# A recommendation tower on eight cores: copies selected one step later, the fourth one in its own chunk

### Which function is being tuned?

```python
def cin_layer(h0, h, W):
    return einsum('bid,bjd,ijk->bkd', h0, h, W.reshape(F0, Fi, K))
e = stack([tbl_f[ids[:, f]] for f in range(39)], axis=1)     # 2048 x 39 x 32
conv1 = cin_layer(e, e, W1)                                  # K = 128
hidden1, final1 = conv1[:, :64], conv1[:, 64:]
conv2 = cin_layer(e, hidden1, W2)                            # K = 128
z = sum(concat([final1, conv2], axis=1), axis=2)
h = relu(concat([z, dense_ctx], axis=1) @ W_top1 + b_top1)
h = relu(h @ W_top2 + b_top2)
y = h @ W_top3
```

### Which lines change?

The selection of the next chunk's first three copies stands behind steps 4, 5 and 6 (before: all four behind steps 3, 4, 5, 6; in the first chunk behind 5, 6, 6 instead of 5, 5, 6, 6). The fourth copy is selected behind step 0 of its own chunk, and ScalarE moves it out first in that chunk. `prepare` for the next chunk stands one step later on VectorE (behind step 3's product, except in the first chunk). The second part of the second group's copy on ScalarE stands behind the first copy-out instead of the second.

```diff
--- before.py
+++ after.py
@@ -131,8 +131,9 @@
 SPREADS_BEFORE = list(itertools.accumulate([0] + [len(g) - 1 for g in GROUPS]))
 
 
-SELECT_AFTER = [[5, 5, 6, 6]] + [[3, 4, 5, 6]] * (CHUNKS - 1)
-PREPARE_AT = [4] + [2] * (CHUNKS - 1)
+
+SELECT_AFTER = [[5, 6, 6]] + [[4, 5, 6]] * (CHUNKS - 1)
+PREPARE_AT = [4] + [3] * (CHUNKS - 1)
 GRAM_STEPS = [1, 3, 6]
 SPREAD_AT = 5
 WARM_SECOND = 8
@@ -553,12 +554,12 @@
             for chunk in range(CHUNKS):
                 for t in range(STEPS):
                     hidden_step(chunk, t)
-                    if chunk == 0 and t == 0:
-                        select_copy(0, LAST_COPY)
+                    if t == 0:
+                        select_copy(chunk, LAST_COPY)
                     if chunk == 0 and t == LOOK_UP_AT:
                         look_up(1)
                     if chunk < CHUNKS - 1:
-                        for u in range(COPIES):
+                        for u in range(LAST_COPY):
                             if SELECT_AFTER[chunk][u] == t:
                                 if chunk == u == 0:
                                     pe.wait_ge(copied, COPIES)
@@ -674,11 +675,13 @@
 
 
                 for t in range(STEPS):
+                    if chunk and t == 0:
+                        copy_out(chunk, LAST_COPY)
                     if chunk < CHUNKS - 1:
-                        for u in range(COPIES):
+                        for u in range(LAST_COPY):
                             if SELECT_AFTER[chunk][u] == t:
                                 copy_out(chunk + 1, u)
-                        if chunk and t == SELECT_AFTER[chunk][1]:
+                        if chunk and t == SELECT_AFTER[chunk][0]:
                             gram_copy(chunk - 1, 1, (1,))
                     if chunk and t in GRAM_STEPS[0:len(GROUPS[chunk - 1])]:
                         j = GRAM_STEPS.index(t)
```

### Where does the old version spend its time?

One profiled execution on the slowest core, in us unless ns is written; L12 is line 12 of the kernel. 1 busy time (PEld: TensorE's weight loads), 2 busy tenths in 40 slices (PEclk: granted clock), 3 DMA queues, 4 the chain that ended last, 5 costly groups with the idle time before them and its releaser, 6 DMA issues.

```text
span 173.3 us, 3561 instructions; the slowest of 8 cores (167.9 to 173.3 us)
## 1 busy us (share of the span) xinstructions
PE 134.6 (78%) x1512; PEld 76.2 (44%) x1512; DVE 105.8 (61%) x174; ACT 92.3 (53%) x180; POOL 77.4 (45%) x68
## 2 busy tenths in 40 slices
PE   0949277495368978991598974967999999999995
PEld 0409133282112442350362522612544377779993
DVE  1299793976368496970948938346995973036031
ACT  5455155010354467973169870558697974937020
POOL 2885655867557585856758576580000000000000
PEclk9999969879567899998589996599999999999999
DMA  4910100000000000000000000000980000000000
GB/s 67 304 41 8 18 5 11 12 9 11 8 15 4 11 11 8 11 11 15 7 9 11 8 11 11 11 10 5 322 327 13 0 6 0 2 4 0 0 4 0
DMA packets 3109, 5.81 MB, mean 34 GB/s; under 512 B 1282, under 2 KB 2579, under 8 KB 2836
## 3 DMA queue, kind: packets, MB, share of 16 engines
q1 hardware_dynamic: 1044, 4.52, 8.4%
q0 software_dynamic: 2048, 1.05, 4.1%
HBM read 5.57 MB, written 0.00 MB: 32 GB/s over the span
## 4 chain that ended last, share of the span: by engine, by line
POOL 30%; PE 27%; DMA 21%; issue 10%; ACT 4%; DVE 4%; another core or an unknown queue 2%; DVEq 0%
POOL emb_main L362 30%; DMA emb_main<-in_main_table,rows_main 20%; PE psum L443 7%; PE psum L466 5%; PE psum L419 5%; ACT arena L607 3%; PE psum L503 2%; DVE blocks L748 2%; PE psum L469 2%; PE psum L393 1%; PE psum L485 1%; PE psum L484 1%; DMA ids<-in_ids 1%; PE psum L412 1%
## 5 line engine op out<-in xcount | busy, mean ns | idle before, releaser
L362 POOL DMA_INDIRECT emb_main<-in_main_table,rows_main x64 | 77.2, 1206 | 39.8 <-DMA emb_main<-in_main_table,rows_main 24.0
L748 DVE TENSOR_TENSOR blocks<-copies 128x768 f32<-128x768 f32 (+1 forms) x84 | 67.8, 862 | 27.2 <-PE psum L419 14.3
L419 PE MATMUL psum<-blocks,w_pairs 128*32 128x384 f32 (+1 forms) x576 | 51.3, 479 | 1.4 <-DVE blocks L748 0.8
L595 ACT ACTIVATE copies<-psum 128x1536 f32<-128x1536 f32 (+1 forms) x24 | 31.2, 1309 | 34.0 <-PE psum L393 25.9
L607 ACT ACTIVATE arena<-psum 32x240 f32<-32x240 f32 (+5 forms) x116 | 36.0, 310 | 16.7 <-PE psum L443 15.4
L419 PEld LDWEIGHTS psum<-blocks,w_pairs 128*32 128x32 f32 x576 | 16.6, 114 | 26.0 <-issue 21.9
L393 PE MATMUL psum<-emb_main,select 32*128 32x384 bf16 (+1 forms) x96 | 8.6, 349 | 22.9 <-DVE last_main L711 11.8
L443 PE MATMUL psum<-xdiag,turned 128*103 128x156 f32 x128 | 22.5, 332 | 0.5 <-issue 0.3
L443 PEld LDWEIGHTS psum<-xdiag,turned 128*103 128x103 f32 x128 | 19.6, 191 | 6.5 <-issue 5.6
L393 PEld LDWEIGHTS psum<-emb_main,select 32*128 32x128 bf16 x96 | 2.6, 93 | 37.1 <-issue 21.7
L632 ACT ACTIVATE xdiag<-turned 32x468 f32<-32x468 f32 (+1 forms) x24 | 13.3, 554 | 0.3
(11 more groups left out here) (49 smaller groups left out, 86.3 us busy)
## 6 DMA issues: line engine op xcount, KB each, us to landing
weights<-in_finals SPq DMA_DIRECT2D x1, 1728.0 KB, 9.4
weights<-in_layers SPq DMA_DIRECT2D x1, 1028.0 KB, 11.9
emb_main<-in_main_table,rows_main POOLq DMA_INDIRECT x64
arena<-in_rest_tables SPq DMA_DIRECT2D x1, 896.0 KB, 5.9
select<-in_selections SPq DMA_DIRECT2D x1, 256.0 KB
w_pairs<-in_pairs SPq DMA_DIRECT2D x1, 224.0 KB
blocks<-in_pairs SPq DMA_DIRECT2D x1, 224.0 KB
ids<-in_ids SPq DMA_DIRECT2D x1, 36.5 KB, 1.7
```

Source lines behind the costliest of these rows:

```text
L362: pool.indirect_dma_start(out=emb_main[:, at * D:(at + 1) * D], out_offset=None, in_=main_table, in_offset=bass.IndirectOffsetOnAxis(ap=ro ...
L419: mm = nc.tensor.matmul(hidden[32 * q:32 * q + 32, half, 0:width], w_pairs[:, t, half * HALF_HID:(half + 1) * HALF_HID], block_of[:, q * w ...
L595: nc.scalar.activation(copy_of(chunk, u).rearrange("p (q n) -> p q n", q=Q), selection_banks(n)[:, :, 0:PLACES[chunk] * D], ACT.Copy).then ...
L748: op = nc.vector.tensor_tensor(blocks[:, (n - 1) % RING, cols], copy_of(chunk, u)[:, cols], copy_of(chunk, v)[:, cols], ALU.mult)
```

### How fast was the old version?

| | before |
|---|---|
| time, median of 3 runs | 173.9 us (173.83 to 175.38) |
| the profiled execution: its own time | 175.1 us |
| its span on the slowest core (core 5) | 173.3 us |
| spans of the eight cores | 167.9 to 173.3 us |
| TensorE busy, of the slowest core's span | 134.6 us (78%) |
| VectorE | 105.8 us (61%) |
| ScalarE | 92.3 us (53%) |
| GpSimd | 77.4 us (45%) |
| chain that ended last, by engine | GpSimd 30%, TensorE 27%, DMA 21%, issue 10%, ScalarE 4%, VectorE 4% |

### What did the forecast say?

Gathers were taken to bound the kernel up to chunk five, TensorE the last chunk. A gain of 2 to 3 us against a loss of 3 to 3.5 us was netted at +0.5 us: 174.4 us, range 171.2 to 176.8.

### Did it help?

The edit cost 1.4% of the run time.

| | before | after |
|---|---|---|
| time, median of 20 runs each | 174.54 us | 179.45 us |
| ratio (95% interval) | | 1.0136 (1.0087 to 1.0185) |
| the profiled execution: its own time | 175.1 us | 183.95 us |
| its span on the slowest core (core 5 in both) | 173.3 us | 182.1 us |
| spans of cores 0 to 3 | 167.9 to 169.4 us | 170.7 to 173.3 us |

A forecast was written before the change was run, and what follows sets the result against it.

The forecast's parts named there:

- the fourth below: Chunks five and six: the group comes about 1 us later, and the last chunk takes the fourth selection, about 0.6 us.
- the gathers set the pace up to the fifth chunk: Chunks one to five: embeddings land about 22 us apart, the fifth's at 104.83 us; the change acts only after that.
- chunk five begins 2 to 3 us earlier: Chunk four to five: second copy selected right behind the first, not at 113 us; gain 2 to 3 us.
- the second copy's place behind more of ScalarE's work: Chunk five to six: near 8 us from the end of the group to the new chunk, where 6.2 passed before.
- The sum on an undisturbed core: Whole kernel: net of the gain before chunk five and the loss after it, +0.5 us, giving 174.4 us.
- a loss of 3 to 3.5 us: Chunk five to six: later second copy, later group and the fourth selection in the last chunk, together 3 to 3.5 us.
- a stall of 3.55 us which no engine explains: Rival on the chain: the stall falls beside waits, time about 171.2 us; chance of faster 0.31.

The follow-up runs named there:

- all turns filled: Changed kernel with eight extra TensorE matmuls, result unread, behind the third selection at the end of chunks two to five; 1.0125 (1.0054 to 1.0195) of the time before.

### Why was the prediction wrong?

The forecast was 174.4 us, half a microsecond more than the 173.9 us it started from and so no change that counts. Measured was 1.36% more (0.87 to 1.85%). The main cause is the new order behind chunks four and five, the last two places where copies of a next chunk are selected: with the new order there alone the kernel took 1.0167 of the time before (1.0061 to 1.0274), with it behind the first three chunks alone 0.9929 (0.9870 to 0.9988). The step that failed is the fourth below: the forecast put the slow clock behind TensorE's new idle time at nothing. Stages are told of core 1, one of the cores of one die whose waits all have a visible releaser ("undisturbed").

1. *That the gathers set the pace up to the fifth chunk, and that the change acts only behind them.* Right for the undisturbed cores, which wait 3.5 to 4.0 us for chunk five's gather after the change too, and the two runs just named divide the time so: the new order costs nothing in the early chunks alone. It does not hold for all cores of the other die, as told at the end of this section.

2. *That chunk five begins 2 to 3 us earlier, since the second copy can be selected right behind the first.* Right in its mechanism and slightly too small. On core 1, from the preparation of chunk five on VectorE, step 0 of chunk five starts after 9.48 us instead of 12.91 us. A slow group also went away: before, TensorE had been idle for 3.23 us ahead of the first selection and the group behind it took 2.61 us, where 1.84 us is its length at full clock.

3. *That the second copy's place behind more of ScalarE's work makes it near 8 us from the end of chunk five's second group to the last chunk, 6.2 us before.* Right: 7.97 us and 6.27 us on core 1. The chain is group copy 2.30, copy-out 1.02, rest 1.12, copy-out 1.02, a product of 1.29 and the turning of 1.04 us.

4. *That the group comes about 1 us later, and that the fourth selection costs the last chunk about 0.6 us.* This step failed. From step 0 of chunk five to its second group 10.09 us pass instead of 7.60 us on core 1, 2.5 us more; from step 0 of chunk six to the step behind the first final sums 9.10 us instead of 6.66 us, 2.4 us more: 4.9 us for two terms that the forecast had at 1.6. What it left out follows from its own third point: if the turning comes later, TensorE stands idle. It did for 1.97 and 1.66 us ahead of the two chunks, and for another 0.23 and 0.55 us behind step 0; in the stretches around it the granted clock fell to 0.66 and 0.76, from 1.00 before. Step 1 took 2.31 us instead of 1.50 us and, in the last chunk, 1.94 us instead of 1.07 us; the group behind it 2.27 us instead of 1.81 us. The rest of the last chunk's 2.4 us is the selection itself and 0.55 us in which it waits for the copy-out ahead of it.

   The Trainium skill, page "TensorE: Matmul & The Clock Gate", section "What's actually happening" in Part 1, says that "the default state is throttled, and activity releases the throttle". The trace agrees: the last chunk's step 1 takes 1.07 us behind filled time and 1.94 us behind idle time.

   With eight matmuls of no use in that idle time (1.90 us in all), and nothing else changed, the granted clock was 1.00 again, step 1 took 1.07 us, and core 1 took 65.4 us from the preparation of chunk five to the end, against 68.0 us for the change and 64.8 us before. The two terms then measure 1.1 us (8.69 against 7.60 us) and 0.8 us (7.42 against 6.66 us), near the forecast's 1 and 0.6 us: what was missing is the clock. On all four undisturbed cores the filled kernel took 64.9 to 65.4 us. Core by core that is 1.0 to 3.2 us less than the change (two of the four had lost the clock at the last turn only), and it leaves them within 0.6 us of before, which is what the forecast had for the whole.

5. *The sum on an undisturbed core.* Gain 3.4 us, loss 4.2 us from step 0 of chunk five to step 0 of chunk six (19.83 against 15.63 us), and 2.4 us behind it: +3.2 us, where the forecast had +0.5 us (its own terms, a gain of 2 to 3 us and a loss of 3 to 3.5 us, leave 0 to 1.5 us).

6. *That a stall of 3.55 us which no engine explains could fall beside other waits and make the time 171.2 us.* It did not. Waits without a visible releaser stand in both kernels, on the cores of one die (2.9 to 11.4 us in cores 4 to 7 before); cores without them are the undisturbed ones of this section. With the order of before put back for the last chunk's copies alone, undisturbed cores were quicker than before the change (62.4 to 63.8 us against 64.8 to 65.3 us), yet the slowest cores, with 9.9 and 20.8 us of such waits, were not.

What stays open: how much of the 1.4% of the slowest core is the clock. With all turns filled the ratio was 1.0125 (1.0054 to 1.0195), beside 1.0162 (1.0048 to 1.0276) for the change itself, which does not separate them; the slowest core of the filled run held 21.1 us of ScalarE's unexplained waits. The traces narrow it on two sides. From the turning of chunk five's sums to the end, all eight cores took 37.4 to 37.5 us before, 39.4 to 39.8 us with the change and 38.1 to 38.2 us with the turns filled, so the clock's 1.3 to 1.6 us there count on the slowest core too. And slack is gone ahead of chunk five: before, all four cores of the die with unexplained waits still waited 2.6 to 4.7 us for its gather; with the change, in two profiles, two of the four cores of such a die didn't wait for it at all, nor did two of the four with all turns filled. Before, the slowest core had such a wait of 5.98 us ahead of 44.5 us and still waited 3.76 us for chunk five's gather; without that slack a wait so early makes the core late. That this is the rest of the loss is argued and not shown: no run gave the slack back while it kept the turns filled.

Of the parts of the change, the shift of the first three copies by a step is what costs on an undisturbed core, together with the later preparation and the moved part of the group copy, which no run separates from it. These without the fourth copy's move took 70.6 us there, more than the whole change, since a fourth selection put behind the third waits 2.87 us for ScalarE ahead of step 0; the fourth copy alone in its own chunk took 65.4 to 66.5 us. In time the fourth copy alone was still 1.0187 (1.0091 to 1.0283), with a VectorE wait of 3.29 us of unknown cause on its slowest core.

### What carries over to other kernels?

Where one engine's handover (here the turning of the sums) moves later, ask what the engine behind it does meanwhile: an idle TensorE costs its idle time and then also the slower steps behind it (here 1.3 to 1.6 us at the last turn). An order that is right while gathers set the pace can be wrong in the chunks behind the last gather, where the engines wait for each other instead; try it for the two parts of the kernel by themselves. Look also at how much wait for a gather a new order leaves on the slower cores: it is what takes up a late engine. And where cores differ by waits that nothing explains, judge a change by stages on cores without them as well as by the time.

### What was not expected of the hardware?

The granted clock fell behind idle times of 1.66 us, one step of 0.67 us and another 0.55 us idle, and not at every such place: at the turn ahead of chunk five, with 1.97 to 1.99 us idle on all four undisturbed cores, two ran on at 1.00 (18.4 us between the turnings) and two did not (19.8 and 20.0 us), in one execution of one program. Eight matmuls of 1.90 us in all kept it at 1.00 at both turns.

ScalarE and VectorE have waits without a visible releaser on the cores of one die, up to 21.1 us in a core, and none on the cores of the other die; in most runs it was cores 4 to 7, in the runs with all turns filled and the changed kernel beside it, on another chip, cores 0 to 3. Their cause was not tried.
